# A four-layer graph network: another order of the first layer's work, its value product in two pieces

### What is the reference?

```python
# x: (16, 512, 128), adj: (16, 512, 512) int32
h = jnp.maximum(_layernorm(x, axis=-1), 0.0)
x = x + _L0_gnn_ref(h, adj, Wq, bq, Wk, bk, Wv, bv, Wo, bo, gamma, beta)
...
# _L0_gnn_ref, H = 4 heads of D = 32
q, k, v = proj(Wq, bq), proj(Wk, bk), proj(Wv, bv)
attn = jnp.einsum('bhnd,bhmd->bhnm', q, k) * D ** -0.5
attn = jnp.where(adj[:, None, :, :] == 0, NEG, attn)
attn = jax.nn.softmax(attn, axis=-1)
out = jnp.einsum('bhnm,bhmd->bhnd', attn, v)
out = out.transpose(0, 2, 1, 3).reshape(Bx, Nx, C) @ Wo.T + bo
# then a layernorm of out with gamma and beta
```

### What was edited?

On TensorE the value product `weigh` is issued in two pieces for a batch instead of four, the rows' transposes of the next batch stand first in a step, and scores, transposes and projections are interleaved differently. ScalarE, VectorE and GpSimd get other orders of the same operations. The rows of x are loaded one step ahead, and the adjacency load is issued later in GpSimd's step. Three instead of two rounds of the first batch are plain.

```diff
@@ -188,3 +188,3 @@
     STACK = 16 * PARTS
-    PLAIN = 2
+    PLAIN = 3
     LAGS = 4
@@ -245,4 +245,6 @@
             b0, b1 = found[0], found[1]
-            if b0 and b0.n != 2:
+            if b0 and b0.n < 2:
                 load_x(b0)
+            elif b0 and b0.n + 1 < BATCH:
+                load_x(Batch(b0.n + 1))
             if not b1:
@@ -274,2 +276,5 @@
             b0, _, _, b3, b4 = found
+            if b0:
+                if b0.n == 0:
+                    load_adj(b0)
             if b4:
@@ -278,7 +283,2 @@
                 post.on_pool(nc, pool, b4, s["yn_ready"], b4.n)
-            if b0:
-                if b0.n == 0:
-                    load_adj(b0)
-            if b0 and b0.n >= 1:
-                load_adj(b0)
             if b3:
@@ -297,2 +297,6 @@
                 nc.gpsimd.tensor_tensor(by_tile(yg[:]), by_tile(yn[:]), gamma, ALU.mult).then_inc(s["yg_ready"], 1)
+            if b0:
+                norm.on_pool(nc, pool, b0, s["h_ready"], b0.n)
+            if b0 and b0.n >= 1:
+                load_adj(b0)
             if b4:
@@ -305,4 +309,2 @@
             if b0:
-                norm.on_pool(nc, pool, b0, s["h_ready"], b0.n)
-            if b0:
                 if b0.n >= 1:
@@ -386,2 +388,4 @@
             masked_scores(b2, 0, 1)
+            if b3 and b3.n < BATCH - 1:
+                reciprocals(b3)
             masked_scores(b2, 0, 2)
@@ -389,4 +393,2 @@
             masked_scores(b2, 1, 0)
-            if b3 and b3.n < BATCH - 1:
-                reciprocals(b3)
             masked_scores(b2, 1, 1)
@@ -400,6 +402,12 @@
             masked_scores(b2, 1, 3)
-            if b3:
-                divided(b3)
+            if b0:
+                dve.wait_ge(x_got[b0.n % 3], 16 * (b0.n // 3 + 1))
+                norm.moments_of(nc, dve, x_tiles(X, b0), b0)
+            if b0:
+                norm.aggregates(nc, dve, b0)
             masked_scores(b2, 2, 0)
             masked_scores(b2, 2, 1)
+            masked_scores(b2, 2, 2)
+            if b3:
+                divided(b3)
             evacuate(b2, 1, 1)
@@ -407,16 +415,8 @@
                 low_half(b1, "k", khi, klo, w["bk"][:, 0:1])
-            masked_scores(b2, 2, 2)
-            if b1:
-                mask(b1)
-            if b0:
-                dve.wait_ge(x_got[b0.n % 3], 16 * (b0.n // 3 + 1))
-                norm.moments_of(nc, dve, x_tiles(X, b0), b0)
             masked_scores(b2, 2, 3)
-            evacuate(b2, 2, 1)
             masked_scores(b2, 3, 0)
             masked_scores(b2, 3, 1)
+            evacuate(b2, 2, 1)
             if b1:
                 values(b1)
-            if b0:
-                norm.aggregates(nc, dve, b0)
             masked_scores(b2, 3, 2)
@@ -425,3 +425,4 @@
                 outputs(b3)
-            evacuate(b2, 3, 1)
+            if b1:
+                mask(b1)
             if b3:
@@ -429,6 +430,7 @@
                 post.moments_of(nc, dve, lambda t: y[:, t * DIM:(t + 1) * DIM], b3)
-            if b3:
-                post.aggregates(nc, dve, b3)
+            evacuate(b2, 3, 1)
             if b2 and b2.n == BATCH - 1:
                 reciprocals(b2)
+            if b3:
+                post.aggregates(nc, dve, b3)
         return lambda t, stages=None: step(found_at(t, LAGS, stages))
@@ -483,15 +485,14 @@
             evacuate(b3, 3, 2)
-            exponentials(b2, 0, 0)
-            evacuate(b3, 3, 3)
-            exponentials(b2, 0, 1)
             if b1:
                 rectify(b1)
+            exponentials(b2, 0, 0)
+            exponentials(b2, 0, 1)
+            evacuate(b3, 3, 3)
             exponentials(b2, 0, 2)
-            evacuate(b2, 0, 0)
-            exponentials(b2, 0, 3)
-            exponentials(b2, 1, 0)
             if b1:
                 high_half(b1, "q", qhi, w["bqs"][:, 0:1])
+            exponentials(b2, 0, 3)
+            exponentials(b2, 1, 0)
+            evacuate(b2, 0, 0)
             exponentials(b2, 1, 1)
-            evacuate(b2, 0, 2)
             exponentials(b2, 1, 2)
@@ -499,2 +500,4 @@
                 shares(b3)
+            evacuate(b2, 0, 2)
+            exponentials(b2, 1, 3)
             evacuate(b2, 0, 3)
@@ -503,6 +506,5 @@
                 high_half(b1, "k", khi, w["bk"][:, 0:1])
-            exponentials(b2, 1, 3)
             exponentials(b2, 2, 0)
-            evacuate(b2, 1, 2)
             exponentials(b2, 2, 1)
+            evacuate(b2, 1, 2)
             evacuate(b2, 1, 3)
@@ -511,8 +513,8 @@
             exponentials(b2, 2, 3)
-            evacuate(b2, 2, 2)
             exponentials(b2, 3, 0)
             exponentials(b2, 3, 1)
+            exponentials(b2, 3, 2)
+            evacuate(b2, 2, 2)
             evacuate(b2, 2, 3)
             evacuate(b2, 3, 0)
-            exponentials(b2, 3, 2)
             exponentials(b2, 3, 3)
@@ -559,13 +561,12 @@
 
-        def weigh(b, half, tiles):
+        def weigh(b, half):
             if not b:
                 return
-            if tiles[0] == 0:
-                g = 4 * b.n + 2 * half + 1
-                pe.wait_ge(s["v_ready"], b.n + 1)
-                pe.wait_ge(s["probT_act"], 3 * g + ON_ACT[3])
-                pe.wait_ge(s["probT_dve"], g + 1)
-                if half == 0 and b.n >= 1:
-                    pe.wait_ge(s["oT_ready"], b.n)
-            for mt in tiles:
+            g = 4 * b.n + 2 * half + 1
+            pe.wait_ge(s["v_ready"], b.n + 1)
+            pe.wait_ge(s["probT_act"], 3 * g + ON_ACT[3])
+            pe.wait_ge(s["probT_dve"], g + 1)
+            if half == 0 and b.n >= 1:
+                pe.wait_ge(s["oT_ready"], b.n)
+            for mt in range(TILES):
                 for hd in range(HEADS):
@@ -575,4 +576,3 @@
                                             skip_group_check=True)
-            if tiles[-1] == TILES - 1:
-                last.then_inc(s["pv_done"], 1)
+            last.then_inc(s["pv_done"], 1)
 
@@ -603,20 +603,18 @@
             b0, b1, b2, b3 = found
+            if b1:
+                rows_to_columns(b1)
             for hd in range(HEADS):
                 scores(b2, 0, hd)
+            if b1:
+                pe.wait_ge(s["hT_ready"], b1.n + 1)
+                nc.tensor.matmul(psW[:], w["wqT"][:], hT[:], start=True, stop=True).then_inc(s["q_psum"], 1)
             transpose_probs(b3, 3, 3)
             scores(b2, 1, 0)
-            if b1:
-                rows_to_columns(b1)
             transpose_probs(b2, 0, 0)
             scores(b2, 1, 1)
-            weigh(b3, 1, (0, 1))
             scores(b2, 1, 2)
             scores(b2, 1, 3)
-            scores(b2, 2, 0)
-            if b1:
-                pe.wait_ge(s["hT_ready"], b1.n + 1)
-                nc.tensor.matmul(psW[:], w["wqT"][:], hT[:], start=True, stop=True).then_inc(s["q_psum"], 1)
             transpose_probs(b2, 0, 1)
-            transpose_probs(b2, 0, 2)
-            weigh(b3, 1, (2, 3))
+            scores(b2, 2, 0)
+            weigh(b3, 1)
             if b3:
@@ -624,4 +622,5 @@
             scores(b2, 2, 1)
+            transpose_probs(b2, 0, 2)
+            scores(b2, 2, 2)
             transpose_probs(b2, 0, 3)
-            transpose_probs(b2, 1, 0)
             if b1:
@@ -633,9 +632,10 @@
                                  ).then_inc(s["k_psum"], 1)
+            transpose_probs(b2, 1, 0)
+            scores(b2, 2, 3)
             transpose_probs(b2, 1, 1)
             transpose_probs(b2, 1, 2)
-            scores(b2, 2, 2)
-            scores(b2, 2, 3)
             scores(b2, 3, 0)
-            transpose_probs(b2, 1, 3)
             scores(b2, 3, 1)
+            transpose_probs(b2, 1, 3)
+            scores(b2, 3, 2)
             if b1:
@@ -651,8 +651,6 @@
             transpose_probs(b2, 2, 0)
-            transpose_probs(b2, 2, 1)
-            scores(b2, 3, 2)
             scores(b2, 3, 3)
+            transpose_probs(b2, 2, 1)
+            weigh(b2, 0)
             transpose_probs(b2, 2, 2)
-            weigh(b2, 0, (0, 1))
-            transpose_probs(b2, 2, 3)
             if b3:
@@ -665,5 +663,5 @@
                 last.then_inc(s["proj_psum"], 1)
+            transpose_probs(b2, 2, 3)
             transpose_probs(b2, 3, 0)
             transpose_probs(b2, 3, 1)
-            weigh(b2, 0, (2, 3))
             transpose_probs(b2, 3, 2)
```

More of the change, by code:

```diff
@@ L400, in step @@
             masked_scores(b2, 1, 3)
+            if b0:
[3 more added lines that the diff above has]
+                norm.aggregates(nc, dve, b0)
+            masked_scores(b2, 2, 0)
+            masked_scores(b2, 2, 1)
+            masked_scores(b2, 2, 2)
             if b3:
                 divided(b3)
-            masked_scores(b2, 2, 0)
-            masked_scores(b2, 2, 1)
             evacuate(b2, 1, 1)
@@ L429, in step @@
                 post.moments_of(nc, dve, lambda t: y[:, t * DIM:(t + 1) * DIM], b3)
+            evacuate(b2, 3, 1)
+            if b2 and b2.n == BATCH - 1:
+                reciprocals(b2)
             if b3:
                 post.aggregates(nc, dve, b3)
```

(53 more changed lines are left out.)

### What does the profiler show before the change?

One profiled execution on the slowest core, in us unless ns is written; L12 is line 12 of the kernel. 1 busy time (PEld: TensorE's weight loads), 2 busy tenths in 40 slices (PEclk: granted clock), 3 DMA queues, 4 the chain that ended last, 5 costly groups with the idle time before them and its releaser, 6 DMA issues. The chain is left out here.

```text
span 943.5 us, 20911 instructions
## 1 busy us (share of the span) xinstructions
PE 851.6 (90%) x6092; PEld 670.3 (71%) x6092; DVE 793.5 (84%) x2479; ACT 790.5 (84%) x1751; POOL 638.9 (68%) x1012
## 2 busy tenths in 40 slices
PE   6799999999999997489999789999999999868887
PEld 3566666766666665378788678788787887757776
DVE  5588888888888887589998398999999999878994
ACT  3689999999889986699999587888878887499995
POOL 4125555555555545999998867878778786459995
PEclk9899999999999999699999899999999999989999
DMA  9977888888877661243342212121121210001112
GB/s 164 123 101 105 120 114 114 117 115 114 111 108 102 91 91 23 45 68 58 57 69 37 32 24 45 23 46 24 25 44 23 46 24 1 1 1 35 46 35 67
DMA packets 56896, 61.02 MB, mean 65 GB/s; under 512 B 3024, under 2 KB 44112, under 8 KB 56784
## 3 DMA queue, kind: packets, MB, share of 16 engines
q1 hardware_dynamic: 31440, 34.52, 25.2%
q0 software_dynamic: 25344, 25.17, 17.8%
HBM read 55.48 MB, written 4.19 MB: 63 GB/s over the span
## 5 line engine op out<-in xcount | busy, mean ns | idle before, releaser
L457 ACT ACTIVATE att_prob<-att_score,att_low 128x512 f32<-128x512 f32 x256 | 182.6, 716 | 14.9 <-DVE att_low L323 14.9
L1198 DVE COPY_PREDICATED kinds_chosen<-kinds_is_kind,kinds_psS 128x256 f32<-128x256 uint16 x512 | 175.6, 441 | 7.5 <-PE kinds_psS L1348 4.3
L323 DVE CUSTOM_DVE_ANT_0 att_score<-att_psS,att_away 128x512 f32<-128x512 f32 x256 | 165.5, 680 | 11.2 <-PE att_psS L541 5.5
L556 PEld LDWEIGHTS att_psT<-all_kept,att_prob 128*128 128x128 f32 x1024 | 117.3, 143 | 54.1 <-issue 34.1
L556 PE MATMUL att_psT<-all_kept,att_prob 128*128 128x128 f32 x1024 | 149.9, 280 | 4.5 <-ACT att_probT L466 4.1
L466 ACT ACTIVATE att_probT<-att_psT 128x512 f32<-128x512 f32 x192 | 111.4, 589 | 12.2 <-PE att_psT L556 9.7
L1346 PE MATMUL kinds_psS<-kinds_hhi,kinds_ahi 128*128 128x512 f32 x256 | 102.5, 400 | 5.9 <-issue 5.9
L1348 PE MATMUL kinds_psS<-kinds_hhi,kinds_alo 128*128 128x512 f32 x256 | 99.9, 390 | 0.0
L1347 PE MATMUL kinds_psS<-kinds_hlo,kinds_ahi 128*128 128x512 f32 x256 | 99.8, 390 | 0.0
L541 PE MATMUL att_psS<-att_ks,att_qs 96*128 96x512 f32 x248 | 92.7, 450 | 7.6 <-issue 7.6
L931 ACT ACTIVATE gat_prob<-gat_leaky,gat_ntop 128x512 f32<-128x512 f32 x128 | 92.7, 729 | 2.8 <-DVE gat_ntop L824 2.8
(11 more groups left out here) (142 smaller groups left out, 2154.9 us busy)
## 6 DMA issues: line engine op xcount, KB each, us to landing
all_adj<-in_adj POOLq DMA_DIRECT2D x48, 512.0 KB, 5.6
att_qs<-att_qhi SPq DMA_DIRECT2D x32, 256.0 KB, 5.3
att_ks<-att_khi SPq DMA_DIRECT2D x32, 256.0 KB, 7.4
all_x<-in_x SPq DMA_DIRECT2D x16, 256.0 KB, 9.0
att_qs<-att_qlo SPq DMA_DIRECT2D x16, 256.0 KB, 7.0
att_ks<-att_klo SPq DMA_DIRECT2D x16, 256.0 KB, 8.6
out<-all_x SPq DMA_DIRECT2D x16, 256.0 KB, 2.3
all_first<-in_first SPq DMA_DIRECT2D x1, 322.5 KB, 3.3
```

Of the source, the lines that this page charges most:

```text
L323: nc.vector.tensor_tensor_reduce(score[:, hd, :], psS[:, hd, :], away[:, b.par, nt * NODES:(nt + 1) * NODES], 1.0, FAR, ALU.add, ALU.min, ...
L457: nc.scalar.activation(prob[:, g % 2, hd, :], score[:, hd, :], ACT.Exp, bias=low[:, g % 2, hd:hd + 1], scale=-1.0, accum_out=total[:, b.pa ...
L556: last = nc.tensor.transpose(psT[:, hd % 2, mt, :], prob[:, g % 2, hd, mt * P:(mt + 1) * P], c["ident"])
L1198: nc.vector.copy_predicated(chosen[:, t % 2, halves[i]], is_kind[:, kind - 1, cols[i]], psS[kind - 1][:, halves[i]]).then_inc(s["score_tak ...
```

### How long did it take before?

| what | before |
|---|---|
| median of 3 runs (lowest to highest) | 942.88 us (940.96 to 945.88) |
| profiled execution: time, span | 945.29 us, 943.5 us |
| PE busy | 851.6 us (90%) |
| VectorE (DVE) busy | 793.5 us (84%) |
| ScalarE (ACT) busy | 790.5 us (84%) |
| GpSimd (POOL) busy | 638.9 us (68%) |
| mean granted TensorE clock | 0.974 |

### What was predicted before the run?

The prediction took ScalarE's idle time, 1.7 us a batch, as the measure of what reordering can win. It summed 943 - 9 (new orders) - 3 (start) + 1 (hand-over to the second layer) = 932 us, range 924 to 942.

### Did it help?

Change in run time: +3.3%.

The changed kernel took 975.56 us (966.8 to 978.07, 4 runs) against 942.58 us for the kernel before: a ratio of 1.0329, 95% interval 1.0296 to 1.0362. It is 33 us slower. The last value product of the first layer begins at 406.6 us instead of 374.4, and the first products of the third layer at 576.3 us instead of 544.6, so the whole loss arises in the first layer and is only carried along afterwards.

The account below looks back on a forecast made before the run.

Parts of the forecast that it names:

- what bounds a batch: First layer, each batch of about 21.2 us: ScalarE's idle time, 1.7 us a batch, measures what another order can win.
- ScalarE's idle 1.7 us a batch: First layer, 150 to 220 us: ScalarE idle 5.6 us in 70, taken as what reordering can win.
- The gain of the new orders: First layer: a batch takes 20.5 to 20.6 us, 0.6 to 0.7 less, about 9 us over some 14 full steps.
- ScalarE's three waits: First layer, per batch: waits for round 3's transposes 0.59 us, first masked scores 0.48, keys 0.24, which the change goes at.
- that for the keys' product: ScalarE's wait for the keys, 0.24 us a batch; their product was to come one transpose earlier.
- that for the transposes: ScalarE's wait for round 3's transposes, which stand behind the projection on TensorE, 0.59 us a batch; to shrink.
- That for the first masked scores: ScalarE's wait for a batch's first masked scores, 0.48 us; rectifying the next batch's rows was to fill it.
- The feared counter-effect: First layer: joined value product starves transposes, ScalarE waits 0.7 us more in each of 14 steps, near 950 us; slower 0.09.
- The start: First batch: eight plain products fill TensorE's 4.73 us gap ahead of the first product from stacked rows, saving 3 us.
- The third plain round: First batch: eight plain products, about 3.5 us on TensorE, take about 2.8 us of later exponentials out; counted 3 us.

### Why was the prediction wrong?

The prediction was 932 us, faster; the measured time is 975.56 us, slower by 3.3%.

**The main cause: the adjacency load was moved next to the stacking of the keys.** The change issues this load about 1.2 us ahead of the three DMAs that stack the parts of the split keys, instead of some 9 us ahead. The last of them, which carries the low part, then lands after 10.0 us instead of 8.6 (medians from 80 to 290 us), and the first scores of the next batch cannot begin before it: TensorE stood 2.1 us on average ahead of them in nine batches of the trace. With only the load put back, the changed kernel took 928.15 us against 943.43 us before; with only the load moved late, the kernel before took 979.55 us. Both directions show it. "DMA: Bandwidth & Descriptors" of the Trainium skill, in "Queues, rings and completion order", says that each DMA engine takes turns between the queues that have work for it. The later landing of the keys, on another queue than the load, agrees with that; how the engines took turns no run here separates.

**The step that failed** is the one on what bounds a batch. The prediction took ScalarE's idle 1.7 us a batch as the measure of what an order can win, and walked one step over the engines alone. It counted no time for the stacking DMAs, and did not price the later issue of the adjacency load at all. The trace of before showed the bound: low keys issued at 208.65 us, landing 8.3 us later, first scores at 217.18 us, a reserve of 0.2 us. In three of ten batches TensorE already stood 0.2 us ahead of the first scores. Anything that delays those DMAs by more lengthens every batch.

**The loop, and the clock.** The longer landing is not all of the delay. After the wait TensorE's granted clock fell to 0.50 in seven of nine batches, and there the way from the first scores to the value product took 6.07 to 6.10 us instead of the 4.52 us with the load put back. So the low keys were issued 13.8 us behind the first scores of their batch instead of 12.5, and landed 10.0 us after that instead of 7.4. Of these 3.9 us the reserve took up about 0.5: a batch took 23.9 us against 20.5 with the load put back, and against 21.2 in the kernel before. The clock is not the origin. The old kernel with the load moved late needed 23.4 us a batch from 150 to 220 us, where its clock was 1.00, and one batch of the changed kernel whose clock stayed up still took 22.8 us. That the clock adds to the loss fits the spread of the changed kernel's four runs: 966.8 us at a mean clock of 0.972, 978.07 us at 0.949.

**The gain of the new orders was right in size, but only in part in kind.** Predicted were 20.5 to 20.6 us a batch; with the load put back a batch takes 20.46 us, and ScalarE is busy for 67.45 of 70 us instead of 64.38. Of ScalarE's three waits that were to shrink, that for the keys' product is gone and that for the transposes fell from 0.59 to 0.33 us a batch (means from 80 to 290 us). That for the first masked scores, which was to be filled, only fell from 0.67 to 0.42. The gain also needed something that was not predicted: the low keys landed after 7.4 us instead of 8.6. With 8.6 us behind an issue at 12.5, an estimate from these traces, the keys alone would have held a batch at 21.1 us. What made them land sooner no run separates, so that the size came out is in part luck. In the changed kernel the wait for the keys hides this gain.

**The feared counter-effect was the wrong one.** The prediction's way to a slower kernel was that the value product in two pieces starves the transposes, with about 950 us. With the load put back and the product still in two pieces the kernel took 928.15 us. With four pieces again and the load late it still took 967.37 us, and the wait ahead of the first scores stayed at 1.5 us a batch.

**The start was mis-sized.** The third plain round (a third round of the first batch from operands that need no DMA) was to save 3 us. Without it, and with the load put back in both, the time is 928.11 us against 928.15 us. It fills a gap for the first batch, but the third batch starts at 66.07 us with it and at 66.26 us without. A small misreading stands in this term: six plain products in 2.74 us are 0.46 us each, not 0.44.

### What carries over to other kernels?

Walk through a new order with the DMAs as one more engine: for every transfer that a step waits for, set its landing time against the start of its first user, and ask what else is in flight then. A transfer with a reserve of 0.2 us is a bound even if no wait shows. Moving one load, two lines, decided between 928 and 976 us here, more than all the reordering of the engines was worth.

### What did the runs show of the hardware?

A wait of 1.9 us on TensorE was followed by a granted clock of 0.79 and then 0.50, and the queries' product took 1.91 us instead of 1.10, so a short DMA wait cost more than its length. It does not always do so. In the changed kernel two waits of 1.90 and 1.92 us left the clock up. In the old kernel with the load late the first scores took 2.04 us after a wait of 2.00 us, and 1.16 us after one of 2.02 us. The same 256 KB stack took 7.4, 8.6, 10.0 or 10.7 us from issue to landing (medians over 80 to 290 us). Moving the adjacency load alone took it from 8.6 to 10.7 us in the old order, and from 10.0 to 7.4 us in the new one. The load itself took 5.5 us in the kernel before, 7.2 us in the changed one, and 10.1 us in the old one with the load late.
